# Loads of the second and third tile's rows and context in front of the large weights, and residual rows loaded apart

## The diff under test

`load(t)`, which issued the rows, the context and the residual rows of one tile one after the other, is cut into three functions. The second tile's rows and context are issued before the scan and expert weights; the third tile's rows and context before the second tile's residual rows and before w1; the fourth tile's rows and context before the third tile's residual rows. From the fifth tile on the order is the same.

```diff
--- before.py
+++ after.py
@@ -448,15 +448,16 @@
                              (wdq_sb[:], w_dq)):
                 sp.dma_start(dst, src).then_inc(s_wsetup, 16)
 
-            def load(t):
-
+            def load_rows(t):
                 reuse(sp, ln_out[0], t)
                 sp.dma_start(x_in[:], xt[bass.ts(t, P), :]).then_inc(s_x, 16)
 
+            def load_context(t):
                 reuse(sp, kv_done, t)
                 sp.dma_start(ctx_sb[:].rearrange("p b c k -> p (b c k)"), ctxT[bass.ds(t * NKC * P, P), :])\
                     .then_inc(s_ctx, 16)
 
+            def load_residual(t):
                 reuse(sp, x1_ready, t)
                 sp.dma_start(x_res[:], xt[bass.ts(t, P), :]).then_inc(s_xres, 16)
 
@@ -464,21 +465,31 @@
                 sp.wait_ge(x3_ready, t + 1)
                 sp.dma_start(out[bass.ts(t, P), :], x3[:]).then_inc(s_store, 16)
 
-            load(0)
+            load_rows(0)
+            load_context(0)
+            load_residual(0)
             sp.dma_start(wuvT_st, w_uvT).then_inc(s_wvalue, 16)
             sp.dma_start(wo_st, w_o).then_inc(s_wvalue, 16)
+            load_rows(1)
+            load_context(1)
             for dst, src in ((win_sb, w_in), (wout_sb, w_out), (wg_sb, wg)):
                 sp.dma_start(dst[:], src).then_inc(s_wscan, 16)
             for dst, src in ((v1_sb, v1), (w2_sb, w2)):
                 sp.dma_start(dst[:].rearrange("p c n -> p (c n)"), src).then_inc(s_wmoe, 16)
-            load(1)
+            load_rows(2)
+            load_context(2)
+            load_residual(1)
             sp.wait_ge(s_value_ev, NP_)
             sp.dma_start(w1_flat, w1).then_inc(s_wmoe, 16)
-            load(2)
-            load(3)
+            load_rows(3)
+            load_context(3)
+            load_residual(2)
+            load_residual(3)
             for n in range(4, T):
                 store(n - 4)
-                load(n)
+                load_rows(n)
+                load_context(n)
+                load_residual(n)
             for n in range(T - 4, T):
                 store(n)
             sp.wait_ge(s_store, 16 * T)
```

## What the kernel has to compute

```python
x = x + xattn(_layernorm(x), ctx_2048, itok_BxS_0_1023, W_kvc, W_dq, W_uq, W_qr, W_uk, W_kr, W_uv, W_o)
x = x + ssm(_layernorm(x), W_in, conv_w, conv_b, dt_bias, A_log, D, norm_w, W_out)
x = x + moe(_layernorm(x), wg, w1, v1, w2)
...
# xattn: kv_c = kv @ W_kvc; q_c = q @ W_dq; scores of (q_nope, k_nope) + rope(q_rope, k_rope); softmax; @ v; @ W_o
# ssm: zxbcdt = x @ W_in.T; causal conv of 4 taps; h = h*dA + dt*B*x; y = C.h + D*x; y*silu(z); rms norm; @ W_out.T
# moe: top 8 of softmax(x @ wg.T); h = silu(x @ w1[e]) * (x @ v1[e]); out += weight * (h @ w2[e])
```

## The kernel as it stood

| | |
|---|---|
| time, median of 3 | 1057.67 us (1056.8 to 1058.78) |
| profiled execution: its time, its span | 1059.14 us, 1057.3 us |
| TensorE (PE) busy | 983.2 us, 93% of the span |
| VectorE (DVE) busy | 752.6 us, 71% |
| ScalarE (ACT) busy | 387.4 us, 37% |
| GpSimd (POOL) busy | 350.0 us, 33% |
| mean granted TensorE clock | 0.989 of full speed |
| moved from and to memory | 28.65 MB in the whole span, 18.56 MB of it before 145 us |

### One profiled run, no edit

How to read it: one execution, slowest core, us unless ns; L and a number is a source line. 1 busy time by engine, 2 the same in 40 slices (tenths; PEclk the granted TensorE clock), 3 DMA queues, 4 the chain that set the end, 5 groups by cost and what they waited for, 6 DMA issues and landing times. The chain is left out here.

```text
span 1057.3 us, 19580 instructions
## 1 busy us (share of the span) xinstructions
PE 983.2 (93%) x7286; PEld 869.6 (82%) x7286; DVE 752.6 (71%) x1639; ACT 387.4 (37%) x1138; POOL 350.0 (33%) x373
## 2 busy tenths in 40 slices
PE   6364799999999999999999999999999999999978
PEld 5344598897979798898989899898989899898968
DVE  3447496885959588695959789695969789694632
ACT  1043344343434434343443434343343434342310
POOL 0111224243332424333343424333243424332322
PEclk9998899999999999999999999999999999999999
DMA  9412000000000000000000000000000000000000
GB/s 358 181 52 90 2 21 2 26 2 27 1 17 11 2 26 2 26 2 27 2 2 26 1 27 2 27 2 27 2 1 27 1 28 1 12 2 7 1 7 6
DMA packets 13345, 28.65 MB, mean 27 GB/s; under 512 B 3424, under 2 KB 9760, under 8 KB 12576
## 3 DMA queue, kind: packets, MB, share of 16 engines
q1 hardware_dynamic: 13216, 26.94, 7.4%
HBM read 24.84 MB, written 2.10 MB: 25 GB/s over the span
## 5 line engine op out<-in xcount | busy, mean ns | idle before, releaser
L1062 POOL TENSOR_TENSOR hT<-gu,e_wT 128x512 f32<-128x512 f32 x96 | 132.5, 1380 | 272.2 <-DVE gu L1378 235.7
L756 PE MATMUL ps_g<-xnT,w_sb 128*128 128x128 f32 x1536 | 191.0, 278 | 0.0
L756 PEld LDWEIGHTS ps_g<-xnT,w_sb 128*128 128x128 f32 x1536 | 183.2, 193 | 8.4 <-issue 7.4
L767 PEld LDWEIGHTS ps_u<-xnT,v_sb 128*128 128x128 f32 x1536 | 181.9, 192 | 8.0 <-issue 7.2
L767 PE MATMUL ps_u<-xnT,v_sb 128*128 128x128 f32 x1536 | 187.3, 275 | 0.0
L778 PE MATMUL ps_y<-w_sb,hT 128*128 128x256 f32 x768 | 183.4, 382 | 1.6 <-POOL hT L1062 1.6
L778 PEld LDWEIGHTS ps_y<-w_sb,hT 128*128 128x128 f32 x768 | 138.4, 190 | 28.5 <-issue 11.6
L1201 DVE TENSOR_TENSOR q_rotary<-ps,c_sb 32x512 f32<-32x512 f32 (+1 forms) x192 | 133.2, 694 | 37.2 <-ACT qT L869 31.5
L1298 DVE SCALAR_TENSOR_TENSOR conv<-xpad,p_sb,conv 128x128 f32<-128x128 f32 x240 | 120.5, 535 | 2.6 <-ACT conv L921 1.4
L878 ACT ACTIVATE probs<-probs,neg_max 128x128 f32<-128x128 f32 x256 | 98.8, 393 | 26.1 <-DVE neg_max L1230 26.1
L975 ACT ACTIVATE g_th<-ps_g 128x512 f32<-128x512 f32 x96 | 57.2, 596 | 138.2 <-PE ps_g L756 138.2
(11 more groups left out here) (150 smaller groups left out, 1401.4 us busy)
## 6 DMA issues: line engine op xcount, KB each, us to landing
w_sb<-w SPq DMA_DIRECT2D x2, 3072.0 KB, 17.6
ctx_sb<-ctxT SPq DMA_DIRECT2D x16, 256.0 KB, 3.0
v_sb<-v SPq DMA_DIRECT2D x1, 3072.0 KB, 18.4
x_in<-xt SPq DMA_DIRECT2D x16, 128.0 KB, 3.2
x_res<-xt SPq DMA_DIRECT2D x16, 128.0 KB, 2.3
w_sb<-w_o SPq DMA_DIRECT2D x1, 2048.0 KB, 9.0
out<-x SPq DMA_DIRECT2D x16, 128.0 KB, 2.5
win_sb<-w_in SPq DMA_DIRECT2D x1, 1160.0 KB, 11.4
```

Of the source, the lines that this page charges most:

```text
L756: ins = mm(ps_g[:, j * P:(j + 1) * P], w1_sb[:, c, g * GW + j * P:g * GW + (j + 1) * P], xnT[:, 2, c, :], start=(c == 0), stop=(c == DC - 1))
L767: ins = mm(ps_u[:, j * P:(j + 1) * P], v1_sb[:, c, g * GW + j * P:g * GW + (j + 1) * P], xnT[:, 2, c, :], start=(c == 0), stop=(c == DC - 1))
L1062: gp.tensor_tensor(hT[:, g % 2, :, :], gu[:, g % 2, :].rearrange("p (c n) -> p c n", c=GC), e_wT[:, t % 2, :].unsqueeze(1).to_broadcast([P ...
```

## A guess before measuring

TensorE is busy nearly all the time after about 131 us, so gains must come in the fill: 10.4 + 5.6 = 16.0 us, 1057.7 - 16.0 = 1041.7 us. Predicted 1041.5 us, between 1037 and 1047 us.

## Measured

The edit saved 1.6% of the run time.

| | before | after |
|---|---|---|
| time, median | 1058.22 us (1056.8 to 1061.27, 4 runs) | 1041.74 us (1039.4 to 1042.69, 4 runs) |
| profiled execution, its span | 1059.14 us, 1057.3 us | 1039.4 us, 1037.6 us |
| TensorE busy, idle (span less busy) | 983.2 us, 74.1 us | 984.0 us, 53.6 us |

The ratio is 0.9837, with a 95% interval of 0.9809 to 0.9866: the kernel is faster by 16.5 us, or 1.6%. The two profiled executions stand further apart, 19.7 us, and all of it is idle time of TensorE: the engine is busy as long as before within 0.8 us.

A forecast was written before the change was run, and what follows sets the result against it.

The forecast's parts named there:

- The main mechanism: In the fill, VectorE's waits for the second and third tiles' rows hold up TensorE's scores; removing both wins 16.0 us.
- All of the first wait would be won: VectorE's wait for the second tile's rows, 10.41 us, goes whole; issued at about 17 us, they arrive before 28.3 us.
- The third tile's rows were late for two reasons, the residual buffer and w1: Rows issued at 75.31 us, behind residual rows (buffer free at 74.46 us) and w1; moved ahead, 5.56 us is won.
- The second wait might be won only in part, since ScalarE had used it to get ahead: VectorE's wait of 5.56 us for the third tile's rows: perhaps only partly won, as ScalarE and GpSimd used it.
- The first scores after a shorter gap might run faster, for 1 to 2 us more: TensorE's first scores after a long gap took 3.75 and 3.39 us against 2.05, which might give back 1 to 2 us.
- No weight would come too late: Scan weights have some 40 us left, w1 is needed near 130 us; otherwise about 1062 us; chance of slower 0.02.

## Afterwards

### Why the prediction was right, and where it was not

The forecast was 1041.5 us, and 1041.74 us was measured. The main mechanism holds, but that the two agree to 0.24 us is partly luck: the four times of the kernel after spread over 3.3 us, and the forecast counted from 1057.67 us, where the kernel before has a median of 1058.22 us over all its runs.

The main cause is the one it named. VectorE works in program order, and twice in the fill it waited for the rows of a later tile, 10.41 us and 5.56 us, with rotary products behind that wait which TensorE needed for its scores. The change, the rows of these two tiles issued ahead of the large weights, took both waits away, 15.97 us together, and the median fell by 16.5 us. With the second tile's rows and context alone in front the kernel took 1049.07 us against 1060.07 us on the same chip, and VectorE's second wait stood at 5.80 us. With the third tile's alone it took 1053.74 us, and the first wait stood. The two halves add up to 17.3 us, which the scatter of the runs does not tell from 16.5 us, so neither is refilled by the other. TensorE's busy time is the same, 983.2 and 984.0 us; its idle time fell by 20.5 us in the profiled executions.

*All of the first wait would be won.* It was: the first tile's scores start 10.66 us earlier, 0.3 us of which come from the start of the kernel. The context went in front as well, and that brought nothing: with the context alone behind the weights the kernel took 1042.97 us, and TensorE didn't wait for it.

*The third tile's rows were late for two reasons, the residual buffer and w1.* Both are needed, and either one taken away ends the wait. With the residual rows put back in front of them, and w1 behind, the rows were issued at 63.62 us, as soon as the buffer was free, and VectorE took them at 68.43 us without a wait; the kernel took 1043.47 us. With w1 put back in front of them, and the residual rows behind, they were issued at 47.63 us and taken at 71.78 us, again without a wait. In the kernel before the buffer held the queue until 74.46 us, and the rows then took 9.8 us to land behind w1, where the same size in front of it took 2.0 us. So once w1 stood behind the rows, loading the residual rows apart was worth nothing that the times show. The order with w1 in front took 1046.57 us nevertheless: the clock granted up to the second tile's scores was 0.78 against 0.91, the output product of the first tile's attention took 5.31 us for 3.62 us, and over the whole span TensorE was busy 4.4 us longer. What lowered the clock is open.

*The second wait might be won only in part, since ScalarE had used it to get ahead.* So it was, and little: from the first tile's attention to the second tile's scores the kernel gained 16.44 - 11.36 = 5.08 us of the 5.56. The difference is a new wait of VectorE of 0.49 us for ScalarE's first convolution tap, at 74.48 us, which did not exist before. In other orders that wait was longer: 1.70 us with the third tile's loads alone in front, 2.12 us with w1 in front of the third tile's rows.

*The first scores after a shorter gap might run faster, for 1 to 2 us more.* This part failed. The first tile's scores took 3.75 us after a gap of 15.47 us and 3.75 us after one of 5.09 us; the second tile's took 3.39 us after 9.18 us and 3.37 us after 2.48 us. The shorter gap did not help because the group still ran at the lower clock: with the second tile's loads alone in front it took the same 3.75 us after a gap of 5.09 us, and there the granted clock reads 0.50. Two other places were faster in the profiled execution after. The products of values and output weights between the two score groups of the first tile took 0.7 us less from start to end (2.04 for 2.73 us), and the second tile's attention output took 3.62 us where it took 5.31, at a granted clock of 1.00 against 0.68. These two are most of what the profiled pair shows above 16 us up to 112 us, but neither belongs to a wait that was removed. The first took between 1.87 and 2.88 us in the seven kernels' traces, and 2.88 us in one with the short gap of 5.09 us. The second took 3.62 us in all six other traces, those with either half of the change alone among them. Elsewhere the clock took back: the products of the scan's x part took 3.26 us for 1.95, and TensorE's busy time came out the same. One profiled execution of each kernel doesn't tell chance from effect.

*No weight would come too late.* None did. The scan weights, now issued from 17.53 us on, are first read at 68.76 us, and w1, issued at 63.47 us, at 114.15 us, and TensorE's waits there name neither. (The forecast had w1 needed near 130 us, which is its place in the kernel before.)

The profiled pair stands 19.7 us apart and the medians 16.5 us, because the profiled execution before took 0.9 us more than its median and the one after 2.3 us less than its own, as the fastest of its four. The fill shows 18.3 us of the 19.7; the rest came after it, where both kernels do the same work in the same order. The interval of the ratio, 1058.22 x (1 - 0.9866) to 1058.22 x (1 - 0.9809), is 14.2 to 20.2 us and holds both. The last part of the change, the fourth tile's rows in front of the third tile's residual rows, was not tried alone; VectorE took those rows without a wait before and after.

### What to carry to other kernels

An engine that works in order stops for the first late operand in its list, even where the instruction belongs to a later tile and the ones behind it are ready; so look in the fill for the engine that waits on a transfer while the bottleneck waits on that engine. When weights and small inputs go through one queue, put the small input that is wanted first in front of the megabytes: 128 KB behind 3 MB took 9.8 us, in front of them 2.0 us. A late transfer can need two causes at once, here a full buffer that held the queue and a large transfer between it and the rows; tried one at a time, either cure was enough to end the wait.

### What the runs showed of the hardware that was not expected

TensorE's recorded clock and its speed disagree early in the kernel. Windows of the kernel before, around three groups of scores (columns as above, the granted clock behind the busy times):

```profile
45.20:48.90 3.70, 3.70 (x18) 3.48 (x18) 0.28 (x1) 0.00 (x0) 0.00 (x0) 1.00 0.02 4
...
92.10:95.50 3.40, 3.37 (x16) 3.23 (x16) 3.29 (x13) 0.59 (x2) 0.00 (x0) 0.57 0.00 0
96.80:98.80 2.00, 1.96 (x17) 1.96 (x18) 1.84 (x6) 0.72 (x4) 0.00 (x0) 1.00 0.04 8
```

The first group runs from 45.18 us for 3.75 us, and the record says full speed, 1.00. A like group at 96.84 us took 2.05 us at 1.00, and the one at 92.14 us took 3.39 us at 0.57. So the first group ran no faster than one at a mean of 0.57, near the lower of the two levels (1.2 and 2.4 GHz). The kernel after shows the same: 3.75 us in a window recorded at 1.00. With the second tile's loads alone in front, the record of the same group reads differently, and its time does not:

```profile
35.85:39.60 3.75, 3.75 (x18) 3.52 (x19) 0.30 (x1) 0.00 (x0) 0.00 (x0) 0.50 0.96 413
```

There the granted clock is 0.50, the lower level, for the same 3.75 us. So 3.75 us is what the group takes at the lower level, and the 1.00 of the other two records overstates what TensorE had, as does the start of the page's clock row. The engine had been idle for 15.47 us and 5.09 us ahead of these groups. In "TensorE: Matmul & The Clock Gate", Part 1, the Trainium skill says that the throttled state is the default and that activity releases it; the durations agree (3.75 against 2.05 us), and so does the record of 0.50; the two records of 1.00 do not.

Nor did the shorter gaps raise the granted clock of the fill: from 95 to 104 us the kernel after was granted 0.72, the kernel before 0.75 in the like stretch (111 to 120 us), and over the whole span 0.987 against 0.989.
